# Index copies ahead of VectorE's table work, and the ones fill in 25 pieces, in a two-layer graph network

## What was changed

The load of `src_i` is issued first of GpSimd's constant loads, with a semaphore of its own. VectorE copies the indices of batches 0 to 3 right behind norm_a for the first edge stage, and ahead of mlp_0 for the second. GpSimd fills the 512 columns of each group with ones as soon as that group's product has read them, in 25 memsets; the two end regions of `acc` are no longer written by the fill.

```diff
+        src_in = sem("src_in")
...
-            (base_i[:], base), (src_i[:], src_t),
+            (base_i[:], base),
...
+            pool.dma_start(src_i[:], src_t).then_inc(src_in, 16)
             for tile, dram in consts:
                 pool.dma_start(tile, dram).then_inc(const_in, 16)
...
-            pool.wait_ge(b_hid, NG)
-            nc.gpsimd.memset(acc[:], 1.0).then_inc(acc_ones, 1)
+            for g in range(NG):
+                pool.wait_ge(b_hid, g + 1)
+                nc.gpsimd.memset(acc[:, g * B + 1:(g + 1) * B + 1], 1.0).then_inc(acc_ones, 1)
...
             pipeline(dve, NG, 4, norm_a)
 
+            dve.wait_ge(src_in, 16)
+            for u in range(4):
+                V.tensor_copy(idx[u][:], src_i[:, u * T:(u + 1) * T]).then_inc(idx0_set, 1)
...
             dve.wait_ge(codes_ready, 1)
-            for u in range(4):
-                V.tensor_copy(idx[u][:], src_i[:, u * T:(u + 1) * T]).then_inc(idx0_set, 1)
             dve.wait_ge(a_acc, NG)
...
+            for u in range(4):
+                dve.wait_ge(g0_in[u], landed(NB, u, 4, 64))
+                V.tensor_copy(idx[u][:], src_i[:, u * T:(u + 1) * T]).then_inc(idx1_set, 1)
             pipeline(dve, NG, 2, mlp_0)
...
-            for u in range(4):
-                dve.wait_ge(g0_in[u], landed(NB, u, 4, 64))
-                V.tensor_copy(idx[u][:], src_i[:, u * T:(u + 1) * T]).then_inc(idx1_set, 1)
             dve.wait_ge(b_norm, NG)
             link(V.tensor_copy(node_row, iota[:]))
-            dve.wait_ge(acc_ones, 1)
+            dve.wait_ge(acc_ones, NG)
```

## The program it belongs to

```python
edge_index = jnp.stack([src, dst])
h = jnp.maximum(_layernorm(x), 0.0)
msg = relu(h[src] + edge_attr);  aggr = segment_sum(msg, dst)           # layer 0
z = (1.0 + eps) * h + aggr;      x = x + relu(z @ W1 + b1) @ W2 + b2
h = jnp.maximum(_layernorm(x), 0.0)
bf = exp(-128 * (dist[:, None] - muk) ** 2)                             # layer 1
bf = ssp(bf @ W1 + b1);          bf = ssp(bf @ W2 + b2)
msg = h[src] * edge_attr * bf * cutoff(dist)
x = x + ssp(segment_prod(msg, dst) @ W3 + b3)      # ssp = softplus - log 2
```

## Where the time went without the edit

| | |
|---|---|
| time, median of 3 runs | 4502.37 us (4499.15 to 4505.67) |
| the profiled execution: its own time, its span | 4503.89 us, 4502.0 us |
| TensorE busy | 3265.8 us, 73% |
| VectorE busy | 3551.3 us, 79% |
| ScalarE busy | 3026.9 us, 67% |
| GpSimd busy | 3247.0 us, 72% |
| mean granted TensorE clock | 0.913 |
| chain that ended last | DMA 39%, issue 26%, GpSimd 16%, VectorE 8% |

### Its profile

The page is one execution under the profiler, slowest core; times in us unless marked ns, Lnnn a source line. Parts: engine busy times, 40 slices in busy tenths (PEclk is TensorE's granted clock), DMA queues, the critical chain, the costliest instruction groups (busy, mean ns, idle before and its releaser), DMA issues.

```text
span 4502.0 us, 87350 instructions
## 1 busy us (share of the span) xinstructions
PE 3265.8 (73%) x19078; PEld 2431.3 (54%) x19078; DVE 3551.3 (79%) x6622; ACT 3026.9 (67%) x6621; POOL 3247.0 (72%) x3376
## 2 busy tenths in 40 slices
PE   3777777777777777777757777777777677677775
PEld 2544444444444444444426666666666666666663
DVE  7888888998988898988876667667667676676676
ACT  5777777777777777777765555555556555555555
POOL 1777777777777777777617777777777777777775
PEclk9999999999999999999988888888888888888888
DMA  5777777777777777777653334344333334343335
GB/s 188 193 204 204 204 205 204 206 206 204 205 206 203 205 205 204 206 205 204 184 184 106 109 106 108 106 108 108 105 109 106 106 108 108 106 108 106 108 107 152
DMA packets 373305, 709.91 MB, mean 158 GB/s; under 512 B 83216, under 2 KB 83344, under 8 KB 372768
## 3 DMA queue, kind: packets, MB, share of 16 engines
q1 hardware_dynamic: 265104, 482.27, 35.5%
q0 software_dynamic: 107664, 223.20, 21.6%
HBM read 569.86 MB, written 135.27 MB: 157 GB/s over the span
## 4 chain that ended last, share of the span: by engine, by line
DMA 39%; issue 26%; POOL 16%; DVE 8%; PE 4%; ACT 3%; DVEq 2%; ACTq 1%; POOLq 0%; SPq 0%
DMA gathered<-h,idx 37%; POOL gathered L350 8%; POOL gathered L332 7%; DVE message L749 2%; PE bank L609 2%; DVE idx L747 2%; PE bank L508 1%; ACT message L486 1%; DVE logs L863 1%; ACT start_rows L484 1%; DVEq L713 1%; DVE idx L837 1%; DVE acc L850 1%; DVEq L747 1%; DMA edges<-x_cols 1%
## 5 line engine op out<-in xcount | busy, mean ns | idle before, releaser
L332 POOL DMA_INDIRECT gathered<-h,idx x1664 | 1624.1, 976 | 598.6 <-issue 397.2
L350 POOL DMA_INDIRECT gathered<-h,idx x1664 | 1570.4, 944 | 537.7 <-issue 443.2
L484 ACT ACTIVATE start_rows<-gathered,cut_start 128x128 f32<-128x128 f32 x1664 | 648.9, 390 | 769.8 <-DMA gathered<-h,idx 742.4
L508 PE MATMUL bank<-ident,message 128*128 128x128 f32 x3428 | 602.5, 305 | 322.7 <-DVE acc L759 261.7
L411 ACT ACTIVATE logs<-logs 128x1024 f32<-128x1024 f32 (+1 forms) x418 | 440.3, 1053 | 387.8 <-DVE logs L740 387.8
L508 PEld LDWEIGHTS bank<-ident,message 128*128 128x128 f32 x3428 | 445.7, 158 | 420.7 <-ACT message L416 355.0
L486 ACT ACTIVATE message<-gathered,cut_rest 128x128 f32<-128x128 f32 x1664 | 642.4, 386 | 0.0
L534 PE MATMUL bank<-basis,w 128*128 128x512 f32 x832 | 470.3, 647 | 234.2 <-ACT basis L440 231.2
L609 PE MATMUL bank<-hot,scan_rows 128*128 128x128 f32 x3328 | 560.6, 322 | 0.0
L603 PE MATMUL bank<-ones_bf 1*128 1x128 bf16 x416 | 95.3, 229 | 581.0 <-DVE acc L850 578.4
L740 DVE SCALAR_TENSOR_TENSOR logs<-logs,bank 128x1024 f32<-128x1024 f32 (+1 forms) x418 | 505.2, 1209 | 3.5 <-ACT logs L428 2.4
(11 more groups left out here) (110 smaller groups left out, 6205.0 us busy)
## 6 DMA issues: line engine op xcount, KB each, us to landing
spread<-in_dist_rows SPq DMA_DIRECT2D x416, 256.0 KB, 3.6
edges<-in_edge SPq DMA_DIRECT2D x416, 256.0 KB, 3.2
filtered_edges<-filtered SPq DMA_DIRECT2D x416, 256.0 KB
edges<-filtered_edges SPq DMA_DIRECT2D x416, 256.0 KB, 2.7
gathered<-h,idx POOLq DMA_INDIRECT x3328
h<-message SPq DMA_DIRECT2D x50, 256.0 KB, 2.1
gathered<-in_x_rows SPq DMA_DIRECT2D x25, 256.0 KB, 2.7
edges<-in_x_cols SPq DMA_DIRECT2D x25, 256.0 KB, 3.6
```

The costliest lines, as they stand in the source:

```text
L332: pool.indirect_dma_start(out=ga[u][:, t * P:(t + 1) * P], out_offset=None, in_=h0_dram, in_offset=bass.IndirectOffsetOnAxis(ap=idx[u][:, ...
L350: pool.indirect_dma_start(out=ga[u][:, t * P:(t + 1) * P], out_offset=None, in_=h1_dram, in_offset=bass.IndirectOffsetOnAxis(ap=idx[u][:, ...
L484: nc.scalar.activation(start_rows[k][:, t * P:(t + 1) * P], ga[u][:, t * P:(t + 1) * P], ACT.Copy, scale=cut_start[:, bass.ds(s * T + t, 1)])
L508: last = nc.tensor.transpose(out_bank[:, t * P:(t + 1) * P], tile_of(t), ident[:])
```

## Expected

GpSimd's gather issues were taken to bound both edge stages. Gains of 16.3 + 9.5 + 15.3 = 41 us, less about 1 for disturbance, gave 40 and a forecast of 4462 us, range 4456 to 4474.

## Timing with the edit

The kernel now needs 0.65% less time.

The time fell from 4503.59 us to 4473.26 us (medians of four runs each): ratio 0.9935, 95% interval 0.9918 to 0.9952, some 30 us. The profiled execution took 4473.25 us, with a span of 4471.4 us. The forecast was 4462.

The account below looks back on a forecast made before the run.

Parts of the forecast that it names:

- GpSimd's gather issues set the pace: Both edge stages: 1664 gather issues keep GpSimd busy, so each microsecond of earlier first gather saves one if others keep up.
- the copies bring 16.3 us in the first stage and 15.3 in the second: Edge stage starts: first gathers move from 102.75 to about 86.5 and from 2350.80 to 2335.5.
- 1.5 us of normalization and 3 of store behind the last shift: Before the second edge stage: added to the last shift at 2330.54, they let gathers go at 2335.5.
- four free buffers cover the time until VectorE comes: First edge stage: four batches of buffers are 20 us of issues, enough for the 17 us until VectorE comes.
- the single memset of 10.87 us cost VectorE 10.75 and that 9.5 would be kept: Before the second stage: memset holds VectorE's tensor_scalar; pieces of 0.43 us rarely meet it, saving 9.5 us.
- less about 1 for gathers and tables disturbing each other: Gathers beside VectorE's table work: about 1 us taken off the gains' sum of 41, leaving 40.
- the way to a slower kernel: Table operations and gathers hold each other up, no lead left, 25 pieces stall VectorE: about 4512 us; slower given 0.02.
- The upper end of the range, 4474: The fill in 25 memsets: 4474 us is where all pieces stall VectorE.

## Review

### Why the prediction was right in its gains and wrong in what it took off

**The main cause of the 30 us** is that the gathers, which set the pace of both edge stages, start earlier: 16.1 us in the first stage and 41.1 in the second (what is left of the first lead included), in one pair of traces. On another chip the index copies made ahead of the table work alone gave 18.1 us, the fill in 25 pieces alone 10.0, and both together 31.9.

**That GpSimd's gather issues set the pace, so that an earlier start is kept:** right. GpSimd's idle time before each issue stayed at 0.3 us, and the last stage's lead reached the end but for 0.4. That 14.0 of the first stage's 16.1 us were left at its last issue was in part luck. In that stage VectorE's `message` operation, with both inputs in SBUF, holds some issues of every execution: 274 before and 254 after, some 6 us less, which hid most of the 4.2 us of long first issues and the 4.0 of a longer plain issue. On the other chip the same stage began 16.1 us earlier than with the fill in pieces alone, and 11.3 were left.

**That the copies bring 16.3 us in the first stage and 15.3 in the second:** right. They brought 16.1, and from the last shift of mlp_0 to the first gather 4.8 us instead of 20.4, so 15.6. The prediction's own terms, 1.5 us of normalization and 3 of store behind the last shift, give 2335.0 and not its 2335.5, which is 15.8 us; either is near.

**That four free buffers cover the time until VectorE comes:** right. The first buffer was free 19.4 us after the first issue began in the first stage, and 16.0 us in the second; the sixteen issues took 24.2 and 25.9 us. Sixteen plain ones would take 19.7, so in the first stage it was the long issues that gave room. When the table operations were made about a third longer, by cutting them in quarters that wait for each other, GpSimd stood 3.2 us for a buffer in the second stage.

**That the single memset of 10.87 us cost VectorE 10.75 and that 9.5 would be kept:** right in kind and near in size; mlp_0 ended 11.5 us nearer to the first stage, and its length varied by 3.6 us among six traces with the pieces. A piece takes 0.53 us, not the 0.43 of a proportional share, but it meets the one operation that it holds, the tensor_scalar of the Newton step, only in part of the groups: 2.8 us over all 25.

**"less about 1 for gathers and tables disturbing each other"** is the step that failed. The prediction had that mechanism, and in full size only as the way to a slower kernel; for the likeliest case it was given 1 us, without a row or a sum behind it. It cost 10.4 in the opening issues alone: the first three issues of the first stage took 7.06 us instead of 2.8, the first seven of the second 12.79 instead of 6.6. With the second stage's table work left out, all seven took 0.95 us and the stage's issues spanned 6.2 us less. The gains were 43.2 us (16.1 + 11.5 + 15.6), which less 10.4 are 32.8; 31.9 was measured on the other chip and 30.3 on the first. In the first pair of traces another 8 us went into a plain issue that was 2.5 ns longer, 4 in each stage, and some 6 came back by the fewer issues held behind `message`. The same code had no such longer plain issue on the other chip, so the change alone does not bring it.

The upper end of the range, 4474, was to be where all pieces stall VectorE. The time came close to it, at 4473.26, but by the other cause.

**How the two disturb each other:** a gather issue that meets a VectorE operation with both inputs in SBUF stands until the operation ends, and takes 0.82 us from there. All 274 long issues of the first stage of the kernel before end so behind `message`, and none behind the operations beside them that read one input from PSUM; in the second stage, where all of VectorE's operations for a batch but the index copy read an input from PSUM, no issue from the thirteenth on took over 1.0 us. A tensor_scalar over the tables, with one input in SBUF, held issues too: two of the seven in the second stage ended 0.11 to 0.12 us behind one.

So it is the length of the single operation that counts: with each cut in quarters, a wait behind each quarter, the 10.4 us fell to 1.2 with more VectorE time beside the issues than before. Part of that was luck: two such quarters last 1.25 us, just the step of the issues. With quarters back to back, at 1.06 us for two, it was 5.7.

The Trainium skill, "SBUF — State Buffer", section "Who interferes with whom", has VectorE and GpSimd share one pair of ports, held for a whole instruction by whoever came first, and has a VectorE instruction with two SBUF inputs contend with a GpSimd instruction that reads SBUF. The traces agree in that: waits for a whole operation, with 0.82 us behind its end whatever its length (0.6, 0.7 or 1.9 us), not a slow-down in proportion. But only GpSimd waited: VectorE's table operations took 1.9 us beside the issues as they did without, and of the `message` operations that began during an issue none took over 0.69 us, so no issue was seen to hold VectorE for its length. The same section holds from an earlier probe that tensor_tensor did not stall a DMA issued by GpSimd; for these indirect issues, which have an index tile in SBUF as an input, the measured 1.62 us against 0.95 decide otherwise. That the index tile is what makes the difference was not tested.

What stays open: why the first issue of the first stage (3.88 us) was not let through at the end of the first table operation, behind which the second follows without a gap, while the first issue of the second stage was let through at just such an end; with the quarters back to back, too, the very first issue (2.29 us) passed three ends without a gap. Open as well is why the plain issue took 2.5 ns longer in two of eight traces. That executions of the same code differ by 5 us over the first stage is the issues held behind `message`: 294 for 64.2 us in one trace, 271 for 59.4 in another. What sets their number was not followed up.

### What to carry to other kernels

Before work is moved so that it overlaps, name the pairs of operations that will then run side by side, and look in the trace for any place where such a pair already meets. Here the trace of the kernel before had 274 gather issues that ended 0.82 us behind a VectorE operation with both inputs in SBUF. That prices the new pair: a table operation of 1.9 us with such inputs lets one issue through, in place of one each 1.25 us. It also shows a larger loss that the change left in place, 45.4 us of the first stage in the trace after. If a small operation of one engine has to slip in between large ones of the other, it is the length of the single large operation that matters and not their sum; but splitting has its own cost, and showed no gain beyond the intervals where it pushed the last table operation past the free buffers. And a lead can only be as long as the ring of buffers: four batches were 19.7 us of plain issues, and the first buffer came free after 19.4 and 16.0.

### What the runs showed of the hardware

- A VectorE operation of 1.9 us with two SBUF inputs makes a concurrent indirect gather issue 1.6 to 2.3 us long, once 3.9, where it is 0.95 us alone; the reduction out of PSUM in the same stretch (2.47 us for four, from 98.74) left the issues beside it at 0.95.
- The issue ends 0.82 us after the operation that held it, also behind one of 0.69 us (128x512 fp32): 274 issues of the first stage before. Operations of 0.7 to 1.2 us with one input in PSUM held none, and no issue held VectorE: `message` took 0.69 us at most when it began during an issue.
- Beside quarters of about 0.6 us the issues mostly took 1.2 to 1.3 us when the quarters followed each other without a wait, and mostly 0.95 when VectorE waited on itself between them, at 2.47 us for four instead of 2.10.
- GpSimd's memset of 128x512 fp32 took 0.53 us, and the one of 128x12929 took 10.87: 0.43 us for each 512 columns, so about 0.1 us for each further memset.
- The plain gather issue came each 1.2483 to 1.2485 us in six traces and each 1.2508 or 1.2510 in two, and the same code had both: 4 us over 1664 issues.
